# Tap matrices of a depthwise convolution: built in every chunk, or built once, stored and loaded

### Which function is being tuned?

```python
x = x + mamba(layernorm(x), ...)          # x: (8, 2048, 1024), D_INNER = 2048
x = x + ffn(layernorm(x), ...)            # hidden size 3072, integer weights
x = x + causal_attention(layernorm(x), W)
x = x + ffn(layernorm(x), ...)

def mamba(x, W_in, conv_w, W_x, W_dt, b_dt, W_Bp, D_param, W_out):
    xc, z = split(x @ W_in)
    u = silu(causal_depthwise_conv(xc, conv_w))      # four taps for each channel
    dt_raw, B_raw = split(u @ W_x)
    dt = clip(softplus(dt_raw @ W_dt + b_dt), 1e-4, 1.0)
    ub = u * (B_raw @ W_Bp)
    h[t] = h[t-1] * (1 - dt[t]) + ub[t]
    return ((h + D_param * u) * silu(z)) @ W_out
```

### What does the change do?

Pool builds the matrices for the eight pairs of the first chunk only, and stores each to an HBM buffer on its own DMA queue. In the other three chunks SyncE's queue loads them pair by pair, in the same two buffers. A build in the first chunk waits until the store of the pair two before has left the buffer. For the pairs from 8 on, Pool only copies the three carried columns, and counts `m_diag` up after that; the convolution waits for the load as well.

```diff
+    dg_c = nc.dram_tensor("dg_c", [8 * P, 2048], BF16)
...
+    d_dgst, d_dg = [S("d_dgst0"), S("d_dgst1")], [S("d_dg0"), S("d_dg1")]
... sp_program
+        def load_diag(n):
+            if n < NPAIR:
+                if n == 8:
+                    e.wait_ge(d_dgst[0], 16 * 4)
+                    e.wait_ge(d_dgst[1], 16 * 4)
+                e.wait_ge(m_cv, n - 1)
+                p = n % 8
+                e.dma_start(diag[n % 2][:], dg_c[p * P:(p + 1) * P, :]).then_inc(d_dg[n % 2], 16)
+
         for k in range(NKM):
+            load_diag(8 * k + 8)
+            load_diag(8 * k + 9)
             for tt in range(4):
...
                 e.dma_start(xt[tt][:], src[t * P:(t + 1) * P, :]).then_inc(d_x[tt], 16)
-            for tt in range(4):
+            for p in range(2, 6):
+                load_diag(8 * k + 8 + p)
+            for tt in range(2):
+                e.wait_ge(m_xn, 4 * (k + 2) + tt + 1)
+                t = 4 * k + tt
+                e.dma_start(xt[tt][:], x_ext[t * P:(t + 1) * P, :]).then_inc(d_x[tt], 16)
+            load_diag(8 * k + 14)
+            load_diag(8 * k + 15)
+            for tt in range(2, 4):
                 e.wait_ge(m_xn, 4 * (k + 2) + tt + 1)
... pe_program, conv(n)
             e.wait_ge(m_diag, n + 1)
+            if n >= 8:
+                e.wait_ge(d_dg[n % 2], 16 * ((n - 8) // 2 + 1))
             e.wait_ge(m_xcev, n + 1)
... pool_program, taps(n)
-            e.tensor_copy(blocks(xcr[n % 2][:], 1, 520, 2, 3), blocks(halo[:], 8 * p + 1, 4, 2, 3))
+            i = e.tensor_copy(blocks(xcr[n % 2][:], 1, 520, 2, 3),
+                              blocks(halo[:], 8 * p + 1, 4, 2, 3))
+            if n >= 8:
+                i.then_inc(m_diag, 1)
+                return
+            if n >= 2:
+                e.wait_ge(d_dgst[n % 2], 16 * (n // 2))
             row = list(ident[:].ap[0])
...
             e.tensor_mul(blocks(diag[n % 2][:], 0, P, 16, P), one, each).then_inc(m_diag, 1)
+            e.wait_ge(m_diag, n + 1)
+            e.dma_start(dg_c[p * P:(p + 1) * P, :], diag[n % 2][:]).then_inc(d_dgst[n % 2], 16)
```

### What did one profiled run look like?

How to read it: one execution, slowest core, us unless ns; L and a number is a source line. 1 busy time by engine, 2 the same in 40 slices (tenths; PEclk the granted TensorE clock), 3 DMA queues, 4 the chain that set the end, 5 groups by cost and what they waited for, 6 DMA issues and landing times.

```text
span 1918.0 us, 22943 instructions; the slowest of 8 cores (1906.9 to 1918.0 us)
## 1 busy us (share of the span) xinstructions
PE 1782.2 (93%) x8600; PEld 810.6 (42%) x8600; DVE 697.7 (36%) x1047; ACT 473.1 (25%) x591; POOL 248.1 (13%) x235
## 2 busy tenths in 40 slices
PE   5989989988988999999999789989969999999999
PEld 2433433433434444444444344444424444444444
DVE  5366366366374213223112165174323132231111
ACT  2266166165262102102011001241212021020110
POOL 3646155165011000000000100000000000000000
PEclk9999999999999999999999889999989999999999
DMA  8886564433604811021110833042570110210101
GB/s 273 164 121 110 122 99 67 115 48 59 198 22 143 263 66 44 23 88 45 44 44 1 165 114 135 21 182 89 176 241 23 66 45 23 88 45 36 53 1 55
DMA packets 48523, 178.12 MB, mean 93 GB/s; under 512 B 6399, under 2 KB 6655, under 8 KB 46112
## 3 DMA queue, kind: packets, MB, share of 16 engines
q1 hardware_dynamic: 34560, 116.48, 18.8%
q0 software_dynamic: 5792, 31.79, 11.7%
q10 hardware_dynamic: 8064, 28.38, 3.9%
HBM read 174.87 MB, written 52.43 MB: 119 GB/s over the span
## 4 chain that ended last, share of the span: by engine, by line
PE 80%; DVE 7%; DMA 4%; issue 3%; ACT 3%; DVEq 2%; SPq 0%; ACTq 0%
PE ps_s L517 33%; PE ps_s L618 15%; PE ps_s L402 8%; PE ps_s L492 5%; PE ps_s L441 4%; PE ps_s L728 3%; PE ps_s L657 3%; PE ps_s L645 3%; PE ps_s L686 3%; DMA ar<-xs 2%; DVE bns L910 2%; DVE th L965 1%; DVE ub L977 1%; DMA wd<-wd_c 1%; DVEq L980 1%
## 5 line engine op out<-in xcount | busy, mean ns | idle before, releaser
L517 PE MATMUL ps_s<-xnt,wgu 128*128 128x512 bf16 x3072 | 675.0, 382 | 17.6 <-DVE hsb L1000 15.5
L517 PEld LDWEIGHTS ps_s<-xnt,wgu 128*128 128x128 bf16 x3072 | 301.1, 98 | 384.1 <-issue 30.7
L618 PE MATMUL ps_s<-wd,hsb 128*128 128x512 bf16 x1536 | 335.7, 381 | 0.0
L789 ACT ACTIVATE gs<-ps_s 128x512 f32<-128x512 f32 x192 | 114.8, 598 | 768.4 <-PE ps_s L517 768.2
L1000 DVE TENSOR_TENSOR hsb<-gs,ps_s 128x512 bf16<-128x512 f32 x192 | 132.0, 687 | 463.4 <-ACT gs L789 462.9
L402 PE MATMUL ps_s<-xnt,win 128*128 128x512 bf16 x1024 | 240.9, 390 | 2.7 <-DVE win L944 1.4
L618 PEld LDWEIGHTS ps_s<-wd,hsb 128*128 128x128 bf16 x1536 | 150.7, 98 | 183.1 <-issue 3.9
L402 PEld LDWEIGHTS ps_s<-xnt,win 128*128 128x128 bf16 x1024 | 97.5, 100 | 130.4 <-issue 28.5
L1069 DVE SCALAR_TENSOR_TENSOR xr<-ps_s,xr 128x512 f32<-128x512 f32 x64 | 41.2, 686 | 253.0 <-PE ps_s L618 253.0
L441 PE MATMUL ps_s<-xcr,diag 128*128 128x512 bf16 x512 | 120.5, 389 | 10.0 <-ACT u L760 10.0
L1284 POOL TENSOR_TENSOR diag<-ident_s,whl 128x2048 bf16<-128x2048 bf16 x32 | 116.1, 3627 | 0.0
(11 more groups left out here) (99 smaller groups left out, 1155.1 us busy)
## 6 DMA issues: line engine op xcount, KB each, us to landing
xr<-xs SPq DMA_DIRECT2D x52, 512.0 KB, 3.9
wgu<-wgu_c SPq DMA_DIRECT2D x48, 512.0 KB, 10.8
xt<-x SPq DMA_DIRECT2D x26, 512.0 KB, 9.1
wgu_c<-wgu_i POOLq DMA_DIRECT2D x24, 512.0 KB, 10.1
wd<-wd_c SPq DMA_DIRECT2D x48, 256.0 KB, 7.4
ar<-xs SPq DMA_DIRECT2D x20, 512.0 KB, 5.5
win_stage<-w_in SPq DMA_DIRECT2D x8, 1024.0 KB, 15.8
xs<-xt SPq DMA_DIRECT2D x16, 512.0 KB, 3.7
```

The lines of the kernel that those rows point to most:

```text
L517: i = e.matmul(psb[2 * (hi % 2) + gu], wgu[hi][:, col:col + P], fxnt[c % 2][:, dj * 512:(dj + 1) * 512], start=(dj == 0), stop=(dj == ND - 1))
L618: i = e.matmul(psb[4 + 2 * (tt % 2) + half], hsb[hi][:, tt * P:(tt + 1) * P], wd[hi][:, half * 512:(half + 1) * 512], start=(hi == 0), sto ...
L789: e.activation(gs[hi % 2][:], psb[2 * (hi % 2)], AF.Silu, scale=1.0 / 127.0).then_inc(f_silu, 1)
```

### What were the times without the change?

| what | value |
|---|---|
| time, median of 3 runs | 1923.58 us |
| the profiled execution's own time | 1919.54 us |
| its span, slowest core | 1918.0 us |
| busy, share of the span: TensorE / VectorE / ScalarE / Pool | 93% / 36% / 25% / 13% |
| Pool, tap matrices: 32 multiplies | 116.1 us |
| chunks 0 to 3 (first z or dt matmul to output projection) | from about 95, 233, 372 and 510 us |

### Faster or slower?

Change in run time: +0.93%.

| | before | after |
|---|---|---|
| median of 7 runs | 1923.58 us | 1942.99 us |
| ratio after to before, 95% interval | | 1.0093 (1.0071 to 1.0115) |
| span of the profiled execution, by core | 1906.9 to 1918.0 us | 1916.3 to 1946.9 us |
| Pool busy | 248.1 us | 163.2 us |

The kernel became slower by 0.9%, about 18 us. The next table says where the time went. For each core the timeline gives the begin of the first output projection matmul of chunks 0, 1 and 2; the table has the median over the eight cores of the first begin and of the two distances.

A forecast was written before the change was run, and what follows sets the result against it. Most pairs were taken as bound by TensorE's own work, about 12 us a pair, so only waits could shrink. The terms 12 + 7 + 6 - 3 = 22 us gave 1902 us, with 1884 to 1922 us eight times in ten.

The forecast's parts named there:

- The mechanism of the gain: First three chunks: removing 24 of 32 Pool multiplies takes up to 2.6 us out of the chain where clip and multiply meet.
- the first term: TensorE's waits in the first three chunks: 12 us less for ub and 7 us less for u.
- the second: Granted clock after the waits: some 6 us of about 13 us lost over 100 to 500 us should return.
- The direct cost of the stores to Pool: Chunk 0: stores share Pool's queue with the w_in loads, and builds of pairs 6 and 7 wait: about 3 us.
- the one on lead: Added matrix loads: over 10 us of lead, about the 12.6 us a load took at the start; later queues are emptier.
- The slower side: Late loads hold 24 convolutions some 2 us each, start 10 us late, gain only 15 us: about 1966 us.

### Why was the prediction wrong?

**The mechanism of the gain was right; that its size came out was in part luck.** The prediction said that Pool's multiplies lengthen VectorE's clip of dt, from 0.7 to 3.4 us, and that TensorE's waits for the chain behind the clip would shrink by about 19 us in three chunks (12 us for ub, 7 us for u), with 6 us more by the clock. In the chunks 1 and 2, where nothing else went wrong, the gain is 17.0 us, 8.5 us a chunk, or 25.5 us for three, beside 25 us in the sum. ScalarE's waits for the clip fell from 31.1 to 15.2 us there. But TensorE's waits shrank by 9.3 us only, 7.5 us for ub and 1.8 us for u (2.6 us a time instead of 3.5 us, not the 2.3 us less that was put), and some 7.7 us came from matmuls at a granted clock of 1.00 instead of 0.97. At that rate three chunks give about 14 us by waits and 12 us by the clock: the first term was too large, the second too small, and the errors cancel.

**The direct cost of the stores to Pool was small, as predicted.** It was put at 3 us: Pool builds two pairs late because their buffers are still being stored. In the kernel after, on its slowest core, Pool waits 9.0 us in all for stores, 5.5 us at the longest, and TensorE only 1.4 us for a matrix that Pool builds. What it left out is that Pool then issued the loads of w_out, the weights of the output projection, at 87.6 us instead of 79.5 us.

**The step that failed is the one on lead: "the loads have over 10 us of lead, about the 12.6 us that such a load took in the crowded start; later the queues are emptier".** Lead is the time between a load's issue and the need for what it brings. The step asked only when the new loads would arrive, and took their landing time from the old kernel; the sum has no term for a transfer that the new ones hold up. Two things were left out.

First, the change puts a wait in front of work that it does not name. SyncE's queue issues in order; the loads of matrices, with the wait for all eight stores, were put ahead of the four loads of x for the norm of chunk 2. The queue stood 63.4 us, and the x loads were issued at 99 to 101 us instead of from 66 us on. The kernel before had slack for that: it first used these tiles at 127 us.

Second, the landing time was not 13 us at that point but 57.5 us, so the last three of the four tiles came at 155 to 163 us. The DMA engines are fully busy from 60 to 130 us with the loads of w_in and w_out, the stores and the casting transfers of the integer weights (DMA share 1.03 to 1.06); they were so in the kernel before as well (1.02 from 60 to 95 us), but there two x loads were issued ahead of the w_out loads and two beside them, all ahead of the casting transfers, and they landed in 13.7 us at the median. VectorE stood 25.7 and 4.8 us for the tiles, TensorE 32.2 us behind it, and the granted clock over 95 to 200 us fell from 0.93 to 0.95 down to 0.80 to 0.82. On five of eight cores the convolutions also waited 9.1 to 13.5 us for matrices up to the end of chunk 0; on the slowest core that load was issued at 202.5 us and landed at 235.0 us, where its lead was 19 us.

**The main cause of the slowdown is thus that the change pushes the x loads, by a wait and two loads put ahead of them, into a stretch in which w_out and the casting transfers already fill the DMA engines, so that they are both issued and landed late.** Chunk 0 ended 39.7 us later in the median core, chunks 1 and 2 gave 17.0 us back, and about 18 us were lost. With only the casting transfers moved from chunk 0 to chunk 1, and the same order on the queue, the x loads landed in 30.4 us, chunk 0 ended at 200.0 us as in the kernel before, and the kernel was 0.3% faster than before (ratio 0.9967, 0.994 to 0.9995). Order is the second condition: with the x loads issued first the kernel could not be told from the kernel before (1.0007, 0.9967 to 1.0047), though chunk 0 still ended 20 us late, since then two convolutions waited 14.4 us for matrices on the slowest core; and with the x loads held back to 94 us in the kernel before, without any store or matrix load, TensorE waited up to 15.2 us for ub, and the time was 0.4% longer, with an interval that just reaches no change (1.0042, 0.9999 to 1.0084).

**The slower side was named, but not its form.** The prediction's strongest way to slower was a late start of 10 us and 2 us of late landing at each of 24 convolutions, 1966 us in all. In chunks 1 and 2 no core waited for a matrix after 250 us, and in chunk 0 the loss was one long wait for tiles that the change does not touch, and on five cores one or two for matrices.

The range of 1884 to 1922 us missed the 1942.99 us because the first 175 us were treated as a start-up that costs 3 us once; a DMA share of 0.93 for 50 to 100 us and 0.85 for 100 to 150 us was at hand. The share alone would not have given the delay: it had to be read with the order of issue, in which w_out and the casting transfers now go ahead of the x loads.

### What carries over to other kernels?

When a load is put on a queue that issues in order, list what stands behind it there, and ask of each of these how much slack it has against the new wait; the harm may come from a transfer that the change never mentions. Take a landing time from the stretch in which the new transfer runs, and from loads that have as much issued ahead of them: the same 512 KB took 3 to 62 us in one kernel, and at a DMA share of about 1.0 the x loads took 13.7 us in the kernel before and 57.5 us in the kernel after. If the engines are full there, move what can wait (here the casts, needed only hundreds of microseconds later) before adding to them.

### What did the runs show of the hardware that was not expected?

Pool's queue, mostly transfers that cast, held the engines longer for what it moved: between 100 and 230 us, with the x loads first, it had 75.6% of the engines' time for 13.18 MB and SyncE's 16.4% for 5.98 MB, so 5.7% against 2.7% for each MB. The casts go from HBM to HBM and SyncE's loads from HBM to SBUF, so whether the cast itself costs this is not shown. How much of the delay to other queues comes from this, and how much from the bytes alone, no run here separates.

Moving the stores to ScalarE's queue made them land only somewhat sooner, in 8.1 to 10.5 us at a core's median between 60 and 95 us instead of 11.4 to 13.5 us. The Trainium skill says in "DMA: Bandwidth & Descriptors", section "Issuing engines are not separate DMA queues", that transfers from all issuing engines run on the same 16 DMA engines and interleave; this case agrees: the last store, issued from ScalarE's queue at 90.1 us while Pool's w_out loads were on the way, still took 14.8 us.

A clip on VectorE that begins during a multiply of Pool does not run slower throughout, it waits: on core 0 of the kernel before all seven such clips of chunks 1 and 2 ended 0.55 to 0.56 us after the multiply, whether they had lasted 1.38 or 3.47 us, and beside two half multiplies a clip lasted 2.46 us at most. The Trainium skill says in "SBUF — State Buffer", section "Who interferes with whom", that a VectorE instruction in a mode with two ports and one of GpSimd take a shared port pair in turn, and that the later of the two is blocked until the first has finished. The ends of the seven clips agree; in which mode the clip runs is not shown.
